# Graph attention layer: five pieces turned by TensorE and three by DMA, double-width scaling and masking, one semaphore for each row buffer

### What is the reference?

```python
# x: (8192, 256), adj: (8192, 8192), about 0.4% of adj is nonzero
# layer 0 of the reference (the first stage of the kernel, "layer 1" in its author's words)
scores = x @ H_v
logits = where(adj != 0, adj * scores[None, :], lowest)
e = where(adj != 0, exp(logits - rowmax(logits)), 0)
x = layernorm(x + (e / rowsum(e)) @ x)
# the following layer
A = adj + eye;  d = rowsum(A) ** -0.5
x = layernorm(x + relu((d[:, None] * A * d[None, :]) @ (x @ W.T)))
```

### What was edited?

Pieces 0, 2, 4, 6 and 7 of a block are turned by TensorE and 1, 3 and 5 by DMA. One ring of four places for turned weights becomes a ring of three for TensorE's pieces and one of two for the DMA's. The two PSUM buffers `turned` become one, and `absent` in PSUM becomes twice as wide. Scaling, marking and masking work on 2048 columns at a time. Four lookaheads (high rows, low rows, DMA transposes, the low half from PSUM) grow by one step. The buffers of `y` are freed by a semaphore each, incremented by the store's landing and waited for at the buffer's next use; before, the DMA queue waited for the store's landing at the end of each block.

```diff
-    EXP_AHEAD, HIGH_AHEAD, LOW_AHEAD, DMA_AHEAD, PE_AHEAD, PSUM_LOW_AHEAD = 6, 5, 4, 3, 3, 2
-    HIGHS = 3
+    EXP_AHEAD, HIGH_AHEAD, LOW_AHEAD, DMA_AHEAD, PE_AHEAD, PSUM_LOW_AHEAD = 6, 6, 5, 4, 3, 3
+    BY_PE, BY_DMA = [0, 2, 4, 6, 7], [1, 3, 5]
+    PE_PLACES, DMA_PLACES = 3, 2
...
-        turned = [ctx.enter_context(nc.psum_tensor(f"turned{i}", [P, GROUP], F32)) for i in range(2)]
+        turned = ctx.enter_context(nc.psum_tensor("turned", [P, GROUP], F32))
...
-        absent = ctx.enter_context(nc.psum_tensor("absent", [P, GROUP], F32))
+        absent = ctx.enter_context(nc.psum_tensor("absent", [P, 2 * GROUP], F32))
...
+        def await_place(eng, r, off, k, kinds, places):
+
+            i = kinds.index(k) - places
+            back, i = divmod(i, len(kinds))
+            if not static_below(r, number(r, off) + back, 0):
+                eng.wait_ge(multiplied, STEPS * number(r, off + back) + kinds[i] + 1)
+                return True
+            return False
...
             def store(r, off):
...
-                             y[:, off % SLOTS, :]).then_inc(y_stored, 16)
+                             y[:, off % SLOTS, :]).then_inc(y_free[off % SLOTS], 16)
...
             def turn(r, off, k):
-                sp.wait_ge(low_ready, PAIRS * number(r, off) + k // 2 + 1)
+                sp.wait_ge(low_ready, dma_piece(r, off, k) + 1)
                 sp.sem_inc(carried, 1)
-                g = STEPS * number(r, off) + k
-                if not static_below(r, g, RING):
-                    sp.wait_ge(multiplied, g - RING + 1)
+                if await_place(sp, r, off, k, BY_DMA, DMA_PLACES):
                     sp.sem_inc(carried, 1)
...
-                        sp.wait_ge(y_free, number(r, off) + 1)
+                        sp.wait_ge(y_free[off % SLOTS], 16 * uses(r, off))
...
-                if does(t, -1):
-                    sp.wait_ge(y_stored, 16 * number(r, off))
-                    sp.sem_inc(y_free, 1)
...
             def scale(r, off, t, k):
...
-                elif k % 2 == 0:
-                    pool.wait_ge(pe_turned, PAIRS * number(r, off) + k // 2 + 1)
                 else:
-                    await_dma_turned(pool, r, off, k)
+                    last = max(i for i in BY_PE if i <= k + 1)
+                    pool.wait_ge(pe_turned, pe_piece(r, off, last) + 1)
+                    if k + 1 in BY_DMA:
+                        await_dma_turned(pool, r, off, k + 1)
                 pool.wait_ge(adj_summed, PAIRS * number(r, o) + k // 2 + 1)
-                pool.tensor_tensor(chunk(o + 1, k), chunk(o, k), scores[:, k * GROUP:(k + 1) * GROUP],
-                                   ALU.mult).then_inc(scaled, 1)
+                pool.tensor_tensor(chunk(o + 1, k, 2), chunk(o, k, 2),
+                                   scores[:, k * GROUP:(k + 2) * GROUP], ALU.mult).then_inc(scaled, 1)
...
             def high_from_psum(r, off, k):
-                g = STEPS * number(r, off) + k
-                act.wait_ge(pe_turned, PAIRS * number(r, off) + k // 2 + 1)
-                if not static_below(r, g, RING):
-                    act.wait_ge(multiplied, g - RING + 1)
-                act.activation(wT_hi[:, k % RING, :], turned[k // 2 % 2][:, :],
-                               ACT.Copy).then_inc(hi_ready, 1)
+                act.wait_ge(pe_turned, pe_piece(r, off, k) + 1)
+                await_place(act, r, off, k, BY_PE, PE_PLACES)
+                act.activation(pe_hi[:, pe_place(off, k), :], turned[:, :], ACT.Copy).then_inc(hi_ready, 1)
...
             def mark(r, off, k):
...
-                dve.tensor_scalar(absent[:, :], chunk(off, k), 0.0, MASKED, ALU.is_equal, ALU.mult
+                dve.tensor_scalar(absent[:, :], chunk(off, k, 2), 0.0, MASKED, ALU.is_equal, ALU.mult
                                   ).then_inc(marked, 1)
...
             def turn(r, off, k):
-                m = PAIRS * number(r, off) + k // 2
-                pe.wait_ge(exp_done, m + 1)
-                if not static_below(r, m, 2):
-                    pe.wait_ge(lo_ready, m - 1)
+                pe.wait_ge(exp_done, PAIRS * number(r, off) + k // 2 + 1)
+                if not static_below(r, pe_piece(r, off, k), 1):
+                    pe.wait_ge(lo_ready, pe_piece(r, off, k))
```

More of the change, by code:

```diff
@@ L87, in attention_layer @@
         logits = sb("logits", [P, SLOTS, N], F32)
-        high = sb("high", [P, HIGHS, GROUP], F16)
-        wT_hi = sb("wT_hi", [P, RING, GROUP], F16)
-        wT_lo = sb("wT_lo", [P, RING, GROUP], F16)
+        high = sb("high", [P, len(BY_DMA), GROUP], F16)
+        dma_hi = sb("dma_hi", [P, DMA_PLACES, GROUP], F16)
+        dma_lo = sb("dma_lo", [P, DMA_PLACES, GROUP], F16)
+        pe_hi = sb("pe_hi", [P, PE_PLACES, GROUP], F16)
+        pe_lo = sb("pe_lo", [P, PE_PLACES, GROUP], F16)
         y = sb("y", [P, SLOTS, ROW], F32)
-        step_max = sb("step_max", [P, SLOTS, STEPS], F32)
+        pair_max = sb("pair_max", [P, SLOTS, PAIRS], F32)
         pair_exp_sum = sb("pair_exp_sum", [P, SLOTS, PAIRS], F32)
@@ L101, in attention_layer @@
         factor = sb("factor", [P, SLOTS], F32)
-        carrier = sb("carrier", [P, STEPS], F32)
+        carrier = sb("carrier", [P, PAIRS], F32)
         tail_carrier = sb("tail_carrier", [P, 1], F32)
@@ L108, in attention_layer @@
         x_all = logits[:, 1:3, :].rearrange("p a (t d) -> p (a t) d", d=D)
-        early = wT_lo[:, :, :].rearrange("p a j -> p (a j)").bitcast(F32)
+        early = dma_lo[:, :, :].rearrange("p a j -> p (a j)").bitcast(F32)
         h_row = early[:, 0:D]
@@ L155, in attention_layer @@
         low_ready = sem("low_ready")
-        dma_turned = [sem(f"dma_turned{i}") for i in range(RING)]
+        dma_turned = [sem(f"dma_turned{i}") for i in range(DMA_PLACES)]
         carried = sem("carried")
@@ L164, in attention_layer @@
         y_ready = sem("y_ready")
-        y_stored = sem("y_stored")
-        y_free = sem("y_free")
+        y_free = [sem(f"y_free{i}") for i in range(SLOTS)]
         X_PARTS = [(-3, 5), (-3, 7), (-2, 3), (-2, 5)]
@@ L194, in static_below, with dma_piece, pe_piece, dma_place @@
             return isinstance(r, int) and g < n
+        def dma_piece(r, off, k):
+            return len(BY_DMA) * number(r, off) + BY_DMA.index(k)
+        def pe_piece(r, off, k):
+            return len(BY_PE) * number(r, off) + BY_PE.index(k)
+        def dma_place(off, k):
+            return dma_piece(0, off, k) % DMA_PLACES
+        def pe_place(off, k):
+            return pe_piece(0, off, k) % PE_PLACES
+        def await_place(eng, r, off, k, kinds, places):
[5 more added lines that the diff above has]
+            return False
         def await_dma_turned(eng, r, off, k):
-            eng.wait_ge(dma_turned[k % RING], 32 * (2 * number(r, off) + k // RING + 1))
+            rounds = UNROLL * len(BY_DMA) // DMA_PLACES * r + dma_piece(0, off, k) // DMA_PLACES
+            eng.wait_ge(dma_turned[dma_place(off, k)], 32 * (rounds + 1))
         def chunk(off, k, n=1):
@@ L208, in high_place @@
         def high_place(off, k):
-            return high[:, (PAIRS * off + k // 2) % HIGHS, :]
+            return high[:, BY_DMA.index(k), :]
         block = ctx.enter_context(nc.Block())
@@ L215, in _ @@
         def _(sp):
-            sp.sem_inc(y_free, SLOTS)
+            for i in range(SLOTS):
+                sp.sem_inc(y_free[i], 16)
             def load(r, off, c):
@@ L244, in store @@
                 sp.dma_start(y_rows[bass.ds(number(r, off) * P, P), :],
-                             y[:, off % SLOTS, :]).then_inc(y_stored, 16)
+                             y[:, off % SLOTS, :]).then_inc(y_free[off % SLOTS], 16)
             def turn(r, off, k):
-                sp.wait_ge(low_ready, PAIRS * number(r, off) + k // 2 + 1)
+                sp.wait_ge(low_ready, dma_piece(r, off, k) + 1)
                 sp.sem_inc(carried, 1)
-                g = STEPS * number(r, off) + k
-                if not static_below(r, g, RING):
-                    sp.wait_ge(multiplied, g - RING + 1)
+                if await_place(sp, r, off, k, BY_DMA, DMA_PLACES):
                     sp.sem_inc(carried, 1)
-                for to, of in ((wT_hi, high_place(off, k)), (wT_lo, low_place(off, k))):
-                    sp.dma_start_transpose(to[:, k % RING, :].rearrange("p (t i) -> p t i", i=P), of
-                                           ).then_inc(dma_turned[k % RING], 16)
+                u = dma_place(off, k)
+                for to, of in ((dma_hi, high_place(off, k)), (dma_lo, low_place(off, k))):
+                    sp.dma_start_transpose(to[:, u, :].rearrange("p (t i) -> p t i", i=P), of
+                                           ).then_inc(dma_turned[u], 16)
             def period(r, off, t):
@@ L262, in period @@
                     o, there, kk = ahead(off, t, k, DMA_AHEAD)
-                    if there and kk % 2 == 1:
+                    if there and kk in BY_DMA:
                         turn(r, o, kk)
```

(90 more changed lines are left out.)

### What did one profiled run look like?

The page is one execution under the profiler, slowest core; times in us unless marked ns, Lnnn a source line. Parts: engine busy times, 40 slices in busy tenths (PEclk is TensorE's granted clock), DMA queues, the critical chain, the costliest instruction groups (busy, mean ns, idle before and its releaser), DMA issues. The chain is left out here.

```text
span 3352.2 us, 51323 instructions
## 1 busy us (share of the span) xinstructions
PE 3063.2 (91%) x16644; PEld 2234.7 (67%) x16644; DVE 2453.7 (73%) x4415; ACT 2128.7 (64%) x2225; POOL 1804.2 (54%) x1078
## 2 busy tenths in 40 slices
PE   0798989899989898989899799999999999999998
PEld 0565555555555555555555588888888888888887
DVE  7999999899989998989998574455555445454444
ACT  5888888888888888888888454334344444444343
POOL 4999999999999999999998000000000000000000
PEclk9999999999999999999999899999999999999999
DMA  6899999999999999999998665555555555555553
GB/s 240 210 246 232 244 233 242 230 245 232 236 232 242 231 244 223 245 230 244 236 247 196 221 244 194 197 210 195 198 201 199 195 196 200 195 194 190 200 201 120
DMA packets 667782, 730.07 MB, mean 218 GB/s; under 512 B 551856, under 2 KB 601456, under 8 KB 601456
## 3 DMA queue, kind: packets, MB, share of 16 engines
q1 hardware_dynamic: 667504, 726.54, 75.2%
HBM read 575.28 MB, written 16.94 MB: 177 GB/s over the span
## 5 line engine op out<-in xcount | busy, mean ns | idle before, releaser
L570 PE MATMUL acc<-x_parts,wT_hi 128*128 128x512 f16 x4096 | 1378.2, 386 | 168.9 <-DMA wT_lo<-logits 148.8
L304 POOL TENSOR_TENSOR logits<-logits,scores 128x1024 f32<-128x1024 f32 x512 | 1215.5, 2399 | 95.8 <-ACT logits L339 72.8
L856 DVE TENSOR_TENSOR edges_lo<-edges,edges_hi 128x1024 fp32r<-128x1024 f32 x512 | 627.9, 1226 | 689.8 <-ACT edges_hi L779 688.8
L573 PE MATMUL acc<-x_parts,wT_lo 128*128 128x256 f16 x4096 | 1131.1, 276 | 0.6 <-issue 0.6
L779 ACT ACTIVATE edges_hi<-edges 128x1024 fp32r<-128x1024 f32 x512 | 543.0, 1061 | 853.9 <-PE a_acc L962 825.2
L570 PEld LDWEIGHTS acc<-x_parts,wT_hi 128*128 128x128 f16 x4096 | 405.7, 99 | 668.3 <-DMA wT_lo<-logits 174.8
L956 PE MATMUL a_acc<-edges_hi,support 128*128 128x512 f32 x2048 | 800.9, 391 | 20.4 <-DVE support L848 20.4
L959 PE MATMUL a_acc<-edges_lo,support 128*128 128x512 f32 x2048 | 797.7, 390 | 0.0
L962 PE MATMUL a_acc<-edges_hi,support 128*128 128x512 f32 x2048 | 797.6, 389 | 0.0
L748 POOL MEMSET passed<- 128x1 f16 x240 | 24.9, 104 | 1288.9 <-DMA edges<-in_adj_turned 1288.9
L439 DVE TENSOR_SCALAR absent<-logits 128x1024 f32<-128x1024 f32 x512 | 626.7, 1224 | 49.2 <-issue 31.4
(11 more groups left out here) (77 smaller groups left out, 1354.9 us busy)
## 6 DMA issues: line engine op xcount, KB each, us to landing
logits<-in_adj SPq DMA_DIRECT2D x256, 1024.0 KB, 5.3
edges<-in_adj_turned SPq DMA_DIRECT2D x256, 1024.0 KB, 4.6
y_rows<-y SPq DMA_DIRECT2D x64, 130.0 KB, 5.0
y_in<-y_rows SPq DMA_DIRECT2D x16, 520.0 KB, 3.9
x_again<-y_rows SPq DMA_DIRECT2D x16, 520.0 KB, 5.5
logits<-in_x SPq DMA_DIRECT2D x4, 2048.0 KB, 17.4
y<-in_x SPq DMA_DIRECT2D x64, 128.0 KB, 5.0
out<-y SPq DMA_DIRECT2D x16, 512.0 KB, 3.0
```

What stands on the lines that cost most here:

```text
L304: pool.tensor_tensor(chunk(o + 1, k), chunk(o, k), scores[:, k * GROUP:(k + 1) * GROUP], ALU.mult).then_inc(scaled, 1)
L570: pe.matmul(acc[off % 2][:, :], wT_hi[:, k % RING, tile], x_parts[:, j, :, :].rearrange("p a d -> p (a d)"), start=(j == 0), stop=(j == NB ...
L573: mm = pe.matmul(acc[off % 2][:, D:2 * D], wT_lo[:, k % RING, tile], x_parts[:, j, 0, :], start=False, stop=(j == NB - 1), skip_group_chec ...
L856: dve.tensor_tensor(low[:, k % RING, :], edges[:, k // 2 % PLACES, k % 2 * GROUP:(k % 2 + 1) * GROUP], high[:, k % RING, :].bitcast(F32), ...
```

### How long did it take before?

| | us |
|---|---|
| time, median of 3 | 3352.87 (3344.15 to 3356.65) |
| the profiled execution's own time | 3353.98 |
| its span | 3352.2, mean granted clock of TensorE 0.986 |
| TensorE busy (matmul) | 3063.2 |
| VectorE busy | 2453.7 |
| ScalarE busy | 2128.7 |
| GpSimd busy | 1804.2 |

### Faster or slower?

The edit saved 0.67% of the run time.

| | before | after |
|---|---|---|
| time, median of 7 | 3348.53 us (3341.02 to 3356.65) | 3326.60 us (3324.03 to 3329.26) |
| ratio of the runs | | 0.9933, 95% interval 0.9921 to 0.9946 |
| span of the profiled execution | 3352.2 us | 3323.6 us |

The kernel is faster by 22 us; the forecast was 58 us under this median, 62 us under the one it started from. The time of 3326.6 us lies inside the range of 3250 to 3345, but the gain is less than half of the one forecast. All of it arises in the first stage: in the profiles the second stage's products start at 1861.5 us instead of 1890.3 us and last as long as before (to 3308.4 and 3337.0 us, 1446.9 and 1446.7 us).

The account below looks back on a forecast made before the run. The prediction took TensorE to bound a layer 1 block at 26.3 us, plus 0.7 us for stalls: 27.0 us instead of 28.0. That gain times 64, about 62 us, gave 3290 us, range 3250 to 3345.

Parts of the forecast that it names:

- A block takes 28.0 us: Layer 1, 600 to 1200 us, kernel before: 600 / (171.5 / 8) = 28.0 us a block.
- the forecast gain: Layer 1: 1.0 us a block times 64 blocks, about 62 us, giving 3290 us.
- GpSimd does 27.6 us: Layer 1, before: eight multiplications of 2.379 us and four subtractions of 2.151 us make 27.6 us a block.
- the queue's hold and its end: Each block's end: the store's landing no longer holds the DMA queue; no separate size given.
- TensorE's waits for transposed weights: Layer 1: 53 us in the stretch, 2.5 us a block; most should go with emptier DMA and earlier issue.
- The DMA engines lose two of eight transposes: Layer 1, each block: two of eight DMA transposes go, from a DMA share of 0.95.
- TensorE becomes the limit at 26.3 us: Layer 1: TensorE's 25.2 us a block gains eight transposes, about 1.1 us, making it the limit.
- I allow 0.7 us a block for stalls: Layer 1: allowance of 0.7 us a block for stalls, added to TensorE's time.
- the sum of 27.0 us: Layer 1: forecast block time after the change, TensorE's 26.3 us with 0.7 us for stalls.
- the narrow round of turning, copying and subtracting: Pieces 6, 7, 0: 1.0 + 1.2 us plus hand-overs must fit one product step of about 2.6 us.
- The way to the slower side: ScalarE's load waits delay its turned-buffer copy, stopping TensorE: 28.8 us a block, 3404 us; chance slower 0.10.

### Why the size of the gain was wrong though its sign was right

The main cause of the measured outcome: the change replaces one limit by another almost as long. Before, a block took 28.0 us between 600 and 1200 us (27.65 us in the mean over the stage). GpSimd had 27.0 us of work in it and stood idle for 1.0 us, and the larger part of that idle time came from a DMA queue that waited 5.0 us a block for the store to land. Afterwards a ring of waits takes 27.3 us there (27.17 us over the stage). TensorE turns a piece into the one PSUM buffer; ScalarE copies it and then makes the high row of another piece; GpSimd, which needs that row, subtracts and then multiplies by the scores; VectorE masks what GpSimd multiplied and only after that, in its own order, takes the next low half out of the buffer; only then may TensorE turn the next piece.

The runs show both ends. Freeing the queue alone, in the kernel before, gave 3320.7 us, 28 us less. The other parts alone, with the queue still held, gave 3327.7 us, 20 us less. Both together gave 3326.6 us: the gains do not add, and on top of the free queue the other parts cost 6 us. Cutting the ring with a second turned buffer gave 3259.6 us, 67 us less than the change; making GpSimd's multiplications 1.1 us shorter each gave 3260.1 us.

Point by point:

- "A block takes 28.0 us." Right for the stretch from 600 to 1200 us, where 21.45 blocks were multiplied, but the text took the gain per block there times all 64 blocks. Over the whole stage the kernel before took 27.65 us a block and the changed one 27.17 us. The gain is 0.67 us a block in the stretch and 0.48 us in the mean, which is 12 us of the forecast gain.
- "GpSimd does 27.6 us", the sum of the mean lengths. The lengths overlap in the record: 172 of 2.379 us and 85 of 2.151 us add to 592 us, and GpSimd was busy 578 us, or 27.0 us a block. So GpSimd stood idle 1.0 us a block and was not the only limit before. The text named the queue's hold and its end, which was right and alone is worth 28 us, but tied it to TensorE's waits for transposed weights; with the queue freed those fell only from 149 to 123 us in the stage, while GpSimd's idle time fell from 22.0 to 8.9 us in the stretch.
- "The DMA engines lose two of eight transposes." True, the share fell from 0.95 to 0.81. It was not needed for the gain: with the queue freed and all eight transposes kept, the share rose to 0.99 and the time was 3320.7 us. What fewer transposes bring by themselves was not tried.
- "TensorE becomes the limit at 26.3 us, and I allow 0.7 us a block for stalls." This step failed. In the stretch TensorE stood idle 37.1 / 22 = 1.7 us a block, of which 1.3 us is one wait at the one turned buffer for the low half and 0.3 us falls where the loop over six blocks turns round. Its work was 562.9 / 22 = 25.6 us and not 26.3: the turning of the added piece cost the 1.1 us that the text gave it, but the products got shorter, 379 and 273 instead of 387 and 277 ns in the mean, which is 0.8 us for a block's 64 of each, with a granted clock of 1.00 instead of 0.98. The text had no term for that. So the sum of 27.0 us came out near the measured 27.3 us by luck, as the two errors nearly cancel; the 0.3 us left are 20 us of the gain.
- What is left between the forecast gain of 62 us and the measured 22 us is small: the two profiled executions lay 6 us further apart than the medians, and the first product starts 2 us later after the change (102.1 instead of 100.0 us).
- The forecast named the narrow round of turning, copying and subtracting for the adjacent pieces 6, 7 and 0. It did not follow the ring on, through ScalarE's next high row into GpSimd and back by VectorE's masks. That the ring goes there is shown by the shorter multiplication: it gave 67 us although GpSimd was only 89% busy.
- The way to the slower side, ScalarE's waits for loads stopping TensorE, did not come: these waits, 98 us between 600 and 1200 us before, are gone.

The Trainium skill, Perfetto Trace Analysis, section Matmuls, advises that independent groups of products rotate through different PSUM banks, so that ScalarE and VectorE can empty one while the next is filled. This trace agrees: TensorE waits 29.0 us in 600 at the single buffer, and with two buffers of half its size the kernel was 67 us faster.

The Trainium skill, Perfetto Trace Analysis, section Identifying the Most-Contended Engine, picks the engine with the highest occupancy as the one to improve first (TensorE and DMA are judged by other measures there). Of VectorE, ScalarE and GpSimd that would be VectorE after the change (570 of 600 us) and not GpSimd (536), yet shortening GpSimd's work alone gave 67 us. Whether less work on VectorE, which is in the same ring, would have given as much was not tried; occupancy alone would have passed GpSimd over.

### What carries over to other kernels?

When two buffers become one to make room, write down the whole ring that the one buffer closes, through the program order of every engine in it, and not only the engines that touch the buffer; its length is a limit beside the busy times. Look at the waits of the DMA queue itself before crediting an idle data path: a wait for a store's landing holds everything behind it, and freeing it was worth 28 us here where all other parts without it brought 20. Before a gain per round is multiplied by the number of rounds, compare the round in the stretch with the mean over the whole loop (28.0 and 27.65 us here). Take an engine's work from its busy time, divided by the rounds of the same stretch, rather than from the sum of mean lengths.

### What did the runs show of the hardware?

The spans of neighbouring GpSimd instructions overlap in the record by some 0.05 us: in the kernel before 257 of them, of 2.38 and 2.15 us, add to 592 us in a stretch in which GpSimd was busy 578 us. That is 27.6 against 27.0 us a block.

Doing VectorE's marking, which writes to PSUM, on 2048 instead of 1024 columns took 2292 instead of 2 x 1224 ns, 156 ns less for each pair.

A store of 130 KB took 5.1 us to land in the median between 600 and 1200 us with eight transposes a block and 2.3 us with six; the load of x beside it fell from 5.1 to 2.2 us. With the queue free but eight transposes kept the store still took 5.2 us, and with six transposes and the queue held 2.0 us. Whether the number of transposes does it, or when they are issued, was not separated.

Putting an operation of 1.2 us ahead of one of 2.3 us in VectorE's program instead of behind it, with nothing added, made the kernel 135 us slower, 4%.
